# One-hot tiles of a dispatch table, built chunk by chunk on VectorE

**Profile.** One profiled execution on the slowest core, in us unless ns is written; L12 is line 12 of the kernel. 1 busy time (PEld: TensorE's weight loads), 2 busy tenths in 40 slices (PEclk: granted clock), 3 DMA queues, 4 the chain that ended last, 5 costly groups with the idle time before them and its releaser, 6 DMA issues.

```text
span 452.2 us, 8473 instructions
## 1 busy us (share of the span) xinstructions
PE 420.2 (93%) x3104; PEld 221.5 (49%) x3104; DVE 319.6 (71%) x711; ACT 249.8 (55%) x398; POOL 170.1 (38%) x194
## 2 busy tenths in 40 slices
PE   7989899999999999999999989699999999999891
PEld 3554523333333333333356656467666666666560
DVE  7378889999999999993408989565555555544374
ACT  1476758878888888878763403144344434440350
POOL 3049600303030303030101004477877777776042
PEclk9798969999999999999999999899999999999997
DMA  7600000000000000000011048037999999981731
GB/s 255 235 2 1 1 1 1 1 1 1 1 1 1 0 1 2 1 1 1 0 48 46 1 146 349 7 84 237 374 366 373 368 391 372 347 312 43 297 124 46
DMA packets 20532, 54.76 MB, mean 121 GB/s; under 512 B 4513, under 2 KB 8825, under 8 KB 20491
## 3 DMA queue, kind: packets, MB, share of 16 engines
q1 hardware_dynamic: 16075, 45.81, 27.5%
q0 software_dynamic: 4416, 8.41, 5.5%
HBM read 49.74 MB, written 8.13 MB: 128 GB/s over the span
## 4 chain that ended last, share of the span: by engine, by line
PE 72%; DVE 15%; issue 3%; POOL 3%; ACT 3%; DMA 2%; POOLq 0%; DVEq 0%; ACTq 0%
PE PM L1343 14%; PE EP L1570 12%; PE EP L1330 6%; PE EP L1333 6%; PE M L1296 6%; PE PM L1592 4%; PE EP L1433 4%; PE PM L1296 3%; PE PM L1603 3%; PE PM L1510 3%; DVE mx L872 2%; PE EP L1552 2%; DMA QS<-h2rows,tab 2%; DVE x L1161 2%; PE EP L1261 1%
## 5 line engine op out<-in xcount | busy, mean ns | idle before, releaser
L694 ACT ACTIVATE QS<-EP 128x1024 f32<-128x1024 f32 x128 | 124.1, 1022 | 29.0 <-PE EP L1333 28.6
L872 DVE TENSOR_REDUCE mx<-M 128x1 f32<-128x512 f32 x171 | 111.4, 683 | 8.5 <-PE M L1296 5.1
L1343 PE MATMUL PM<-QS,VA 128*32 128x512 f32 x512 | 69.1, 612 | 0.0
L1570 PE MATMUL EP<-w,QS 128*128 128x352 f32 (+1 forms) x244 | 65.0, 475 | 0.0
L872 DVE TENSOR_REDUCE mx<-PM 128x1 f32<-128x512 f32 x85 | 58.1, 683 | 5.6 <-PE M L1296 5.6
L1296 PE MATMUL M<-KT,QT 64*128 64x512 bf16 x171 | 53.4, 395 | 1.8 <-DVE mx L872 1.4
L1330 PE MATMUL EP<-QT,KT 64*128 64x512 bf16 x256 | 50.0, 383 | 0.4 <-ACT QS L694 0.2
L1333 PE MATMUL EP<-QTB,xh 34*128 34x512 bf16 x256 | 49.8, 381 | 0.0
L744 ACT ACTIVATE OT<-EP 128x176 f32<-128x176 f32 x46 | 14.6, 317 | 60.6 <-PE EP L1570 60.6
L1433 PE MATMUL EP<-segu,QSB 128*128 128x352 f32 x128 | 41.0, 464 | 3.2 <-DVE wide L946 2.7
L749 ACT ACTIVATE QS<-EP,modc 128x128 f32<-128x128 f32 x92 | 36.9, 454 | 4.8 <-PE EP L1552 4.8
(11 more groups left out here) (279 smaller groups left out, 621.5 us busy)
## 6 DMA issues: line engine op xcount, KB each, us to landing
w<-in_w SPq DMA_DIRECT2D x61, 544.0 KB, 6.3
w<-ychoice SPq DMA_DIRECT2D x8, 512.0 KB, 7.6
segu<-in_segu SPq DMA_DIRECT2D x1, 1408.0 KB, 10.6
x<-in_x SPq DMA_DIRECT2D x2, 512.0 KB, 5.4
wide<-in_wmod SPq DMA_DIRECT2D x1, 1024.0 KB, 8.0
h2rows<-qkv SPq DMA_DIRECT2D x2, 512.0 KB, 3.6
out<-x SPq DMA_DIRECT2D x8, 128.0 KB, 1.8
sedn<-in_sedn SPq DMA_DIRECT2D x1, 640.0 KB, 10.9
```

The lines of the kernel that those rows point to most:

```text
L694: nc.scalar.activation(PT[n % 3][:, 2 * p:2 * p + 2, :], EP[p][:, :, :], ACT.Exp, scale=HD ** -0.5).then_inc(e_done, 1)
L872: nc.vector.tensor_reduce(out=mx[:, u % 2, q, j, c:c + 1], in_=src, axis=AX.X, op=ALU.max).then_inc(m_free, 1)
L1343: ins = mm(PV[HP * j:HP * j + HP, :], VA[:, tt, g, :], PT[n % 3][:, j, :], start=tt == 0, stop=tt == NT - 1)
L1570: ins = mm(BANK[b][lo:lo + n, 0:I13], XGT[b][:, c * P + lo:c * P + lo + n], w[:, r, c * I13:(c + 1) * I13], start=c == 0, stop=c == NC - 1)
```

**Starting point.**

| what | value |
|---|---|
| time, median of 3 runs | 457.0 us (452.26 to 460.8) |
| profiled execution's own time | 453.96 us |
| its span | 452.2 us |
| PE busy | 420.2 us (93%) |
| DVE busy | 319.6 us (71%), 711 instructions |
| ACT busy | 249.8 us (55%) |
| POOL busy | 170.1 us (38%) |
| mean granted TensorE clock | 0.972 |

**Reference program.**

```python
logits = x @ gate_w.T                                  # 1024 x 60
probs = softmax(logits)
weights, sel = top_k(probs, 4)
cw = zeros((M, E)).at[arange(M)[:, None], sel].add(weights)
def step(acc, ews):                                    # for each of 60 experts
    gu_e = x @ w13_e.T
    h = silu(gu_e[:, :I]) * gu_e[:, I:]
    return acc + cw_e[:, None] * (h @ w2_e.T)
out = shared + sparse
```

**Patch.** The tile `by_block` goes. GpSimd makes its counter a second time as bf16 (`iotab`, 128 wide). For each of the 32 chunks VectorE compares this counter with the chunk's block number and multiplies in the same operation, once by the partition's number and once by the chunk's; a third operation makes the one-hot tile of the row. GpSimd's and ScalarE's multiplies and their semaphores go, and `cells` waits for VectorE alone.

```diff
+        iotab = sb("iotab", [P, P + 1], bf16)
...
-        by_block = hTf.bitcast(bf16)[:, 0:NT * TOPK * NB].rearrange("p (i b) -> p i b", b=NB)
...
-            pool.tensor_copy(iotaf[:, :], numbers).then_inc(s_iota, 1)
+            pool.tensor_copy(iotaf[:, :], numbers)
+            pool.tensor_copy(iotab[:, 0:P], numbers).then_inc(s_iota, 1)
...
-            pool.wait_ge(h2_st, 32)
-            for h in range(2):
-                ch = slice(16 * h, 16 * h + 16)
-                pool.wait_ge(s_eq, h + 1)
-                pool.tensor_tensor(values[:, ch, 0, :], by_block[:, ch, :], iotaf[:, ch].unsqueeze(2).to_broadcast([P, 16, NB]), ALU.mult).then_inc(s_hi, 1)
...
-                if t < 4:
-                    ch = slice(16 * (t - 2), 16 * (t - 2) + 16)
-                    act.wait_ge(s_iota, 4)
-                    act.wait_ge(h2_st, 32)
-                    act.wait_ge(s_eq, t - 1)
-                    nc.scalar.activation(values[:, ch, 1, :], by_block[:, ch, :], ACT.Copy, scale=one_up[:, 0:1]).then_inc(s_lo, 1)
...
+            dve.wait_ge(h2_st, 32)
+
             def choices(h):
...
-                nc.vector.tensor_tensor(by_block[:, ch, :], iotaf[:, 0:NB].unsqueeze(1).to_broadcast([P, 16, NB]),
-                                        blk[:, ch].unsqueeze(2).to_broadcast([P, 16, NB]), ALU.is_equal).then_inc(s_eq, 1)
-                nc.vector.tensor_tensor(by_row[:, ch, :], iotaf[:, :].unsqueeze(1).to_broadcast([P, 16, P]),
-                                        row[:, ch].unsqueeze(2).to_broadcast([P, 16, P]), ALU.is_equal).then_inc(s_one, 1)
+                for i in range(16 * h, 16 * h + 16):
+                    nc.vector.tensor_scalar(values[:, i, 1, :], iotab[:, 0:NB], blk[:, i:i + 1], one_up[:, 0:1], ALU.is_equal, ALU.mult)
+                    nc.vector.tensor_scalar(values[:, i, 0, :], iotab[:, 0:NB], blk[:, i:i + 1], float(i), ALU.is_equal, ALU.mult)
+                    ins = nc.vector.tensor_scalar(by_row[:, i, :], iotab[:, 0:P], row[:, i:i + 1], None, ALU.is_equal)
+                ins.then_inc(s_one, 1)
...
             def cells(h):
 
                 pe.wait_ge(s_one, h + 1)
-                pe.wait_ge(s_lo, h + 1)
-                pe.wait_ge(s_hi, h + 1)
```

More of the change, by code:

```diff
@@ L255, in adaln_layer @@
         ld_plan, s_plan, s_count, s_look, s_route, m_rest = (sem(n) for n in ("ld_plan", "s_plan", "s_count", "s_look", "s_route", "m_rest"))
-        s_eq, s_one, s_lo, s_hi, s_cells, s_read, s_tab = (sem(n) for n in ("s_eq", "s_one", "s_lo", "s_hi", "s_cells", "s_read", "s_tab"))
+        s_one, s_cells, s_read, s_tab = (sem(n) for n in ("s_one", "s_cells", "s_read", "s_tab"))
         h2_st, s_zero, m_next, s_over = sem("h2_st"), sem("s_zero"), sem("m_next"), sem("s_over")
```

**Outcome.** The edit cost 1.5% of the run time.

The changed kernel takes 463.84 us (median of 10 runs, 458.12 to 466.22) against 455.74 us before (10 runs, 452.26 to 460.80). The ratio is 1.0151 with a 95% interval of 1.0104 to 1.0199: slower by about 1.5%, some 7 to 8 us, and outside the range that was forecast. The ratio goes by fast executions alone, and the profiled execution of the changed kernel (465.27 us) is one of its slower ones, at the same mean clock as one of 462.29 us.

What follows compares the result with a forecast made beforehand. The prediction saw two alternating bounds: TensorE nearly full until 283.95 us, then idle behind GpSimd's multiply. Second half 1.1 us earlier, clock 0.6: 457.0 - 1.1 - 0.6 = 455.3 us, range 451 to 459.5.

Steps and rivals of the forecast that it cites:

- The wait before the change: Before the second half's 16 matmuls: TensorE idles from 283.95 us until GpSimd's 4.26 us multiply ends at about 286.0.
- the multiply over 960 elements: Behind the first half on VectorE: 2.04 us beside running GpSimd, 1.16 without, giving back 0.88 us.
- the price of a small operation: VectorE's 48 added small operations: 0.09 to 0.10 us each, 4.5 us a half against 3.6 before.
- two neighbours 0.11 us apart: Two independent VectorE operations of 78 f32 elements in the earlier profile, whose start spacing the estimate per operation used.
- The credit for 2-byte data: Small VectorE operations: 2-byte data shortens only the part of the time that is not fixed; estimate 0.09 to 0.10 us each.
- a shorter idle: TensorE before the second half's matmuls: less idling may keep the clock up, worth up to 0.7 us, 0.6 in the sum.
- The first half: VectorE's first half of the table: ends 0.9 us later, with 0.88 given back by the multiply behind it.
- The stronger way to slower that the prediction named: Small VectorE operations do not overlap: 0.20 us each, 9.6 a half, about 466 us; slower by over 2% had chance 0.04.

**Why the prediction was wrong.**

The forecast was 455.3 us, no measurable change; measured were 463.84 us, a ratio of 1.0151 (1.0104 to 1.0199). The main cause is that VectorE makes the table's tiles in 48 small operations a half that start 0.175 us apart on average, 8.4 us a half instead of 3.6. They lie on the path that sets the end; in the second half that path had held GpSimd's multiply before, 5.9 us from VectorE's start to the table's matmuls against 8.5 now. When the same work was left to VectorE alone but done in 4 wide operations a half, a half took 5.6 us and the kernel 456.67 us, a ratio of 1.0061 (1.0008 to 1.0114).

- **The wait before the change was read rightly.** TensorE waited 2.2 us for GpSimd's multiply before the second half's matmuls, and the change removed that wait. That the multiply over 960 elements would fall from 2.04 to about 1.16 us with GpSimd idle came true (1.15).
- **The step that failed is the price of a small operation.** The prediction took 0.09 to 0.10 us each. It started from two neighbours 0.11 us apart and took something off for 2-byte data. Those neighbours worked with constants; the new operations read one or two columns from memory (one value a partition). With one column the next operation started 0.15 us later, with two 0.21; when the second column was replaced by a constant, 0.15. The step from no column to one, 0.11 to 0.15, is a comparison of different operations and was not isolated. The credit for 2-byte data was real but small: with the 4-byte counter a chunk took 0.60 instead of 0.525 us. At 0.095 us a half would have been 4.5 us; it was 8.4, and 3.9 us too much entered in each half. The trace before also had operations of the same size that start 0.15 us apart; these read a second tensor:

```profile
289.30 0.24 DVE L1072 SCALAR_TENSOR_TENSOR hT<-hT 128x78 f32<-128x78 f32 x1
289.45 0.23 DVE L1073 TENSOR_TENSOR apart<-apart,hT 128x78 f32<-128x78 f32 x1
289.60 0.23 DVE L1074 SCALAR_TENSOR_TENSOR hT<-hT 128x78 f32<-128x78 f32 x1
```
- **The size of the tiles hardly counts at this scale.** The row tile of 128 elements is spaced as the value tile of 78, 0.16 against 0.15 us. The Trainium skill, "VectorE: DVE Perf Modes", in the section on the TRN2 errata, says that small tiles pay a fixed latency each, and gives 58 cycles plus the elements over the mode's factor. By that figure 78 elements in the fourfold mode would take 78 cycles at 0.96 GHz, an estimate of 0.08 us. The same section says that a single operation measured nearer 150 cycles of fixed time; with that the estimate is 0.18 us. The trace has 0.24 to 0.31 us for the duration of such an operation and 0.15 to 0.21 from start to start, and the measurement decides. The page's advice, tiles of 512 elements or more, goes with the 0.54 us that one operation of 1,248 elements took in the place of 16.
- **The clock came out with the wrong sign.** The prediction booked 0.6 us for a shorter idle. The idle grew from 2.2 to 5.7 us. The granted clock was 0.50 to 0.57 from 294 to 305 us, and 12 matmuls took 5.34 us instead of 3.05. From the second half's matmuls to the block-wise work this was 2.4 us more. The clock is not the main cause: with the work in 4 wide operations a half, 12 matmuls ran as slowly behind the wait (5.18 us), and the kernel took 456.67 us. With TensorE fed extra matmuls in the wait the clock stayed at 1.00 there and the matmuls and waits behind took 3.0 us less; but in that execution it had already fallen behind the earlier wait for VectorE, the extra matmuls held the table's back by 1.7 us, and the kernel took 462.88 us, which the noise does not tell from 463.84. What the slow clock costs in every execution stays open. The Trainium skill, "TensorE: Matmul & The Clock Gate", in its part on the clock gate, has a gate that halves the rate of an array that was not busy; the trace agrees, with 0.50 behind the 5.7 us idle.
- **The first half was not forgiving either.** The prediction had it end 0.9 us later and given back at once. It ended 4.8 us later; TensorE waited 3.5 us for the VectorE operation that reads out the shared expert's last sums, queued behind the small ones, and 3.9 us reached the second half.
- **The stronger way to slower that the prediction named came near in its numbers**: 0.20 us each, 9.6 us a half, VectorE done near 295 us, 466 us in all. Measured: 0.175 us, 8.4 us, 294.0 us, 463.84 us. It stood under a chance of 0.04. Its mechanism, operations that do not overlap, is not what the trace shows: they last 0.24 to 0.31 us and overlap by about 0.09, so that the two totals are close is in part luck.
- **Which of the parts costs.** With the row tiles put back into one wide operation the kernel took 463.23 us, no better. With only the row tiles chunk by chunk and the values on three engines it took 458.11 us. The value tiles carry most of the loss: 16 x (0.21 + 0.15) = 5.8 us a half for what had cost VectorE 1.46 us.

**What to carry to other kernels.**

Price many small VectorE operations by the start-to-start time of operations with the same operands (here 0.15 us with one column, 0.21 with two), times their number, and count bytes only afterwards: 48 tiles of 78 to 128 elements cost 8.4 us where 4 wide ones cost 5.6. Taking work over from slower engines did not pay here even in the wide form (456.67 us, ratio 1.0061 to the kernel before); in small operations it cost 1.5%. And where the matrix engine idles at the hand-over, allow for a slow clock behind the idle: here it came behind some waits and not behind others of the same length.

**What the runs showed of the hardware.**

- A small 2-byte VectorE operation stood still for as long as GpSimd ran, in the variant with the values on three engines: the longest of 32 took 2.32 us instead of 0.24 beside a GpSimd multiply of 2.27 us. The Trainium skill, "SBUF — State Buffer", under its terms (shared port pair), says that the two engines hold their common ports exclusively for a whole instruction and the loser blocks; this trace agrees with 2.32 against 2.27 us. The same GpSimd multiply had taken 4.26 us beside VectorE's wide 4-byte comparison of 2.28 us, which had started 0.15 us ahead of it; the 2.0 us more fit GpSimd waiting for that comparison.
- A second column operand costs a small VectorE operation 0.06 us, 0.21 against 0.15 us to the next start.
- The clock does not fall behind the same wait each time. Behind a wait of 3.48 us it stayed at 1.00 in the changed kernel's profile (12 matmuls 3.02 us) and was 0.50 in that of the variant with extra matmuls (5.75 us). Behind a wait of 2.04 us that both kernels have (near 420 and 430 us) 8 matmuls took 2.63 us before and 4.33 in the changed kernel: 1.7 us of difference between two spans where the code and the wait are the same.
